# Moving VectorE's copy of a transposed half behind eight multiplies, in a fused recurrent, attention and expert kernel

## What was changed

In `vector_round`, the wait for the second transposed bank and VectorE's copy of it to zT (signal zsT_hi) move from ahead of the eight multiplies of `scaled` to behind them. No instruction is added or removed.

```diff
--- before.py
+++ after.py
@@ -1904,11 +1904,11 @@
                 dve.wait_ge(C.sem, C.n)
             C.link(dve.tensor_tensor_reduce(out=M.dump_dve[:, :], in0=z[:, q, :], in1=M.ff_rows[:, D:], scale=1.0, scalar=M.bias_square[:, :],
                                             op0=ALU.mult, op1=ALU.add, accum_out=S[:, 9, q:q + 1]))
-        dve.wait_ge(*at("zsT_ps", b, 2))
-        up(dve.tensor_copy(M.zT[:, 1, :], bank(1)), "zsT_hi")
         if heads:
             for q in range(NQ):
                 scaled(b + 1, q)
+        dve.wait_ge(*at("zsT_ps", b, 2))
+        up(dve.tensor_copy(M.zT[:, 1, :], bank(1)), "zsT_hi")
     if front:
 
         def linear_outputs(q):
```

## The computation

```python
def plin(x, w, b):
    return expmap0(logmap0(x) @ w + b)
def _to_heads(p):
    t = logmap0(p).reshape(B, S, H, HD) * (BETA_H / BETA_N)
    return expmap0(jnp.transpose(t, (0, 2, 1, 3)))
...
q = _to_heads(plin(xm, w_q, b_q))
k = _to_heads(plin(xm, w_k, b_k))
v = _to_heads(plin(xm, w_v, b_v))
qt, kt, vt = (logmap0(q), logmap0(k), logmap0(v))
...
x = mobius_add(residual, expmap0(attn_t))
residual = x
xn = layer_norm(logmap0(x))
xm = expmap0(xn * (1 + sc_mlp) + sh_mlp)
ff = plin(plin(xm, w_f1, b_f1), w_f2, b_f2)
ff_t = g_mlp * logmap0(ff)
return mobius_add(residual, expmap0(ff_t))
```

## The kernel as it stood

| | |
|---|---|
| time, median of 3 (lowest to highest) | 2326.94 us (2326.86 to 2327.87) |
| profiled execution: time / span | 2326.94 us / 2325.2 us |
| mean granted TensorE clock | 0.993 |
| TensorE matmul busy | 2204.3 us (95%) |
| VectorE busy | 1580.7 us (68%) |
| ScalarE busy | 1258.4 us (54%) |
| GpSimd busy | 560.5 us (24%) |

### Its profile

One profiled execution on the slowest core, in us unless ns is written; L12 is line 12 of the kernel. 1 busy time (PEld: TensorE's weight loads), 2 busy tenths in 40 slices (PEclk: granted clock), 3 DMA queues, 4 the chain that ended last, 5 costly groups with the idle time before them and its releaser, 6 DMA issues. The chain is left out here.

```text
span 2325.2 us, 94850 instructions
## 1 busy us (share of the span) xinstructions
PE 2204.3 (95%) x39004; PEld 1452.3 (62%) x39004; DVE 1580.7 (68%) x7316; ACT 1258.4 (54%) x4381; POOL 560.5 (24%) x1178
## 2 busy tenths in 40 slices
PE   8899999999999999999988699999999999999999
PEld 6677777777777777777743256464646556464666
DVE  5777777777777777777757685765747476674520
ACT  4555555555555555555565665657565564656432
POOL 0222222242222422224223031222213131221100
PEclk9999999999999999999999799999999999999999
DMA  4111111101001000010010110303030020302020
GB/s 120 36 38 32 38 40 34 45 25 32 29 22 36 23 27 26 23 36 20 22 70 1 53 70 1 132 1 132 1 132 1 30 103 1 132 1 105 0 87 9
DMA packets 51874, 102.64 MB, mean 44 GB/s; under 512 B 10468, under 2 KB 33380, under 8 KB 47348
## 3 DMA queue, kind: packets, MB, share of 16 engines
q1 hardware_dynamic: 48036, 94.06, 11.8%
q10 hardware_dynamic: 3408, 2.52, 0.4%
HBM read 75.53 MB, written 21.04 MB: 42 GB/s over the span
## 5 line engine op out<-in xcount | busy, mean ns | idle before, releaser
L135 PE MATMUL psFI<-wh,Hs 128*8 128x128 f32 (+3 forms) x8192 | 324.7, 276 | 60.4 <-DVE Hs L250 47.2
L135 PE MATMUL psOR<-wh,RH 128*16 128x128 f32 (+3 forms) x8320 | 321.4, 272 | 2.0 <-ACT RH L338 2.0
L135 PEld LDWEIGHTS psFI<-wh,Hs 128*8 128x8 f32 (+3 forms) x8192 | 182.4, 99 | 178.6 <-DVE Hs L250 178.6
L2054 ACT ACTIVATE pexp<-bank 128x1024 f32<-128x1024 f32 x256 | 244.3, 1023 | 35.3 <-PE bank L1384 35.1
L338 ACT ACTIVATE RH<-RT 128x16 f32<-128x16 f32 x512 | 110.8, 216 | 261.3 <-DVE RT L254 261.3
L1262 PE MATMUL bank<-x3T,ew 128*128 128x512 f32 x512 | 238.7, 593 | 0.0
L234 DVE STREAM_TRANSPOSE FIT<-psFI 128x128 f32<-128x128 f32 x512 | 162.0, 316 | 101.4 <-PE psFI L135 98.8
L329 ACT ACTIVATE sFI<-FIT 128x32 f32<-128x32 f32 x512 | 118.6, 232 | 200.7 <-DVE FIT L234 195.7
L135 PEld LDWEIGHTS psOR<-wh,RH 128*16 128x16 f32 (+1 forms) x8320 | 205.7, 104 | 4.4 <-ACT RH L338 3.7
L135 PE MATMUL psG<-wh,Hs 128*8 128x64 f32 (+3 forms) x8192 | 208.3, 219 | 0.0
L1276 PE MATMUL bank<-ew,hidden 128*128 128x256 f32 x864 | 201.0, 379 | 0.0
(11 more groups left out here) (366 smaller groups left out, 4225.9 us busy)
## 6 DMA issues: line engine op xcount, KB each, us to landing
ew<-in_ew SPq DMA_DIRECT2D x32, 1024.0 KB, 9.2
qkv_scratch<-qkvr SPq DMA_DIRECT2D x31, 384.0 KB, 2.8
big<-qkv_scratch SPq DMA_DIRECT2D x7, 1536.0 KB, 7.9
XX<-in_xT SPq DMA_DIRECT2D x31, 256.0 KB, 2.8
x_scratch<-xr SPq DMA_DIRECT2D x32, 128.5 KB, 2.3
x<-x_scratch SPq DMA_DIRECT2D x8, 514.0 KB, 9.6
ada<-ada_scratch SPq DMA_DIRECT2D x8, 512.0 KB, 8.6
out_x<-x SPq DMA_DIRECT2D x7, 512.0 KB, 3.3
```

Source lines behind the costliest of these rows:

```text
L135: last = pe.matmul(bank[32 * j:32 * j + width, :], state(k), weights[:, k, j, cols], start=False, stop=k == KC - 1, tile_position=(0, 32 * ...
L2054: up(act.activation(M.pexp[:, n % 2, 2 * pr:2 * pr + 2, :], M.PS[pr][:, :, :], ACT.Exp, scale=1.0 / math.sqrt(HD)), "exps")
```

## Forecast, written ahead of the run

The prediction took TensorE to bound the kernel where the change acts: 12 us from six steady rounds and 2.8 us from the first, together 15 us, plus 3 to 4 us of clock, gave 2345.5 us, range 2339 to 2354.

## On the chip

Slower: a run takes 0.73% more time than it did.

| | before | with the change |
|---|---|---|
| time, median (lowest to highest) | 2327.4 us (2326.86 to 2328.58) | 2344.71 us (2342.88 to 2345.86) |
| ratio, 95% interval | | 1.0073 [1.0055, 1.0091] |
| profiled execution: time / span | 2326.94 / 2325.2 us | 2343.05 / 2341.3 us |
| TensorE matmul busy | 2204.3 us | 2207.2 us |
| VectorE busy | 1580.7 us | 1581.1 us |

The change costs 17.3 us by the medians, 0.73%. The engines did the same work: TensorE was busy 2.9 us longer, so most of the added time is idle time of TensorE.

The account below looks back on a forecast made before the run.

Parts of the forecast that it names:

- clock term: L1488 in steady rounds: four chances in ten that the gap drops the clock, under 2.6 us each; 3 to 4 us.
- What bounds the spot: At L1488 in steady rounds TensorE sets the pace; the copy to zT's upper half has 0.83 us of slack.
- The delay of a steady round, 2.0 us: Eight multiplies, 2.76 us, ahead of the copy start L1488 2.0 us later; six steady rounds give 12 us.
- Nothing gives the delay back: Attention part: TensorE's waits for exponentials (8.3 us) and VectorE's copies (4.9 us) move along, so swallow none of the delay.
- The first round, 2.8 us: TensorE already waits 2.57 us for the copy before L1488, so all 2.8 us of delay show there.

## Review

### Why the prediction was right in time and direction, and its clock term was not

The kernel runs in rounds; six of them, here called steady, have the multiplies and the work of the experts, and the first has the multiplies alone. L1488 is TensorE's product that reads both copied halves of zT.

The main cause: VectorE's copy of the second transposed bank was ready 0.83 us before TensorE needed it, and the change put 2.77 us of multiplies ahead of it. TensorE, which had no idle time at that place in the steady rounds, now waits 1.80 to 1.89 us for it in each of six rounds, and 5.26 instead of 2.57 us in the first. With the copy moved to ScalarE and the multiplies left in their new place the kernel took 2323.25 us instead of about 2344, and L1488 started without a wait in every steady round; that shows that the late copy is all of the cost.

**What bounds the spot: right.** The forecast read from the timeline before that TensorE's matmuls ran without a break into L1488 and that the copy had 0.83 us of slack. With only two multiplies (0.75 us in their trace) ahead of the copy, L1488 still started without a wait and the kernel took 1.2 us more, with an interval that holds no change; with four (1.42 us), TensorE waited 0.46 us a round and the kernel took 5.9 us more. Nothing but the part beyond the slack is paid.

**The delay of a steady round, 2.0 us: right.** The forecast put 2.76 us of multiplies ahead of the copy and kept its length and the 0.14 us until TensorE starts. The rounds became 2.0 us longer, 134.1 against 132.0 us from one L1488 to the next. That VectorE works strictly in its order carries this sum: TensorE's transposes had been done for more than 2 us when the copy started at 1537.33 us. By the Trainium skill, "TensorE: Matmul & The Clock Gate", section "Architectural detail: the array is 16× 32×32, not 1× 128×128", VectorE and ScalarE are strict first-in, first-out engines; the trace agrees for VectorE, since the copy began only behind the eight multiplies.

**Nothing gives the delay back: right.** The forecast named one way out, that TensorE's later waits for ScalarE's exponentials would swallow the delay. They read 8.3 us before and 8.3 us after. These engines are fed by TensorE and move along with it. The wait for VectorE's copies in the attention part went from 4.9 to 4.5 us, 0.4 us out of 16.

**The first round, 2.8 us: right in kind, too high.** The forecast took L1488's length there as fixed. The wait grew by 2.7 us as forecast, but L1488 itself then took 8.77 us instead of 9.61, as fewer of its matmuls ran at the 1.2 GHz level. Some 20 us later about 0.6 us was lost again: the transposes of the next batch (L1369) ran at the low level for longer, and the last 24 of them took 2.12 us instead of 1.51. That left 2.4 us in one trace; in a second one, with L1488 at 8.52 us, 2.0 us were left. With the copy late in the first round alone the kernel took 2.5 us more.

**The clock term, 3 to 4 us: the step that missed.** The forecast gave the gap in each steady round four chances in ten of bringing the clock down, by the only gap of such a length at hand, that of the first round, where L1488 had lost 2.6 us. Six rounds at four in ten and 2.6 us are 6.2 us, so 3 to 4 us meant a price of 1.3 to 1.7 us, for which it named no row. Measured: L1488 took 7.10 to 7.11 us in all twelve steady rounds of two profiled executions, against 7.03 before, and the granted clock stayed at 1.00. The term was zero there. In the first round TensorE had just run in short pieces with waits between them, and in the steady rounds it comes out of matmuls without a break; that this is what sets the two gaps apart is a reading of the traces, and no run tried it. With eight more multiplies ahead of the copy TensorE waited 5.46 us, and then the clock did fall in all six, for 2.5 us each. By the Trainium skill, "TensorE: Matmul & The Clock Gate", section "What's actually happening", the clock has two levels, 1.2 and 2.4 GHz; the windows agree where they lie wholly on one side, at 0.50 and at 1.00.

Without that term the forecast's own sum is 15 us, about 2342 us. One set of executions had a median of 2344.71 us and another 2342.54 us, 17.3 and 15.5 us over before. The gaps explain 14.0 to 14.4 us: one profiled execution was 13.9 us longer than before, the other 16.1 us, of which 1.6 us arose ahead of the place of the change. Whether the remaining 1 to 3 us of the medians are such offsets or a clock lost in executions that no profile caught stays open. That 2345.5 us came so close to the first set is in part luck: 3 to 4 us of it stand for a cause that did not occur in the profiles.

### What to carry to other kernels

Before an instruction is moved on an engine that works in order, read two numbers: when its result is ready and when the bounding engine asks for it. What is put ahead of it is free up to the difference, less the time until the bounding engine starts behind it, and what goes beyond is paid in every repetition: here 2.76 us against 0.83 us of slack less 0.14 us, six times over, and against no slack in a seventh round. Work whose reader is far away belongs behind the copy that feeds the bounding engine, or the copy belongs on an engine that stands idle there: ScalarE sat idle for 5.25 us ahead of its own copy, did both in 1.1 us, and made the kernel 3.5 us faster than it was before. That gain over the old kernel arose in the first round, where TensorE had waited for the copy: it waited 1.15 us instead of 2.57, and L1488 took 7.11 us instead of 9.61, as the clock stayed up.

### What the runs showed of the hardware that was not expected

- The length of a wait alone did not tell what it costs in clock. In the steady rounds, behind matmuls without a break, waits of 0.46 and 1.80 us left the granted clock at 1.00; waits of 5.46 us brought it to 0.50 six times of six, and it fell 3.2 to 4.6 us into them. In the first round, behind transposes in short pieces, 1.15 us passed without a fall (L1488 took 7.11 us), while in the kernel before the clock fell only 0.8 us into the wait (9.61 us). With two multiplies ahead of the copy and the same short pieces it fell 3.2 us into the wait. So the work just before does not tell it alone either; what sets the moment was not tried. Windows of the first round, in the kernel before (the wait starts at 1279.44 us) and with two multiplies ahead of the copy (it starts at 1280.42 us):

```profile
1280.00:1281.00 1.00, 0.00 (x0) 0.00 (x0) 0.72 (x3) 0.00 (x0) 0.00 (x0) 0.62 0.00 0
1281.00:1282.00 1.00, 0.00 (x0) 0.02 (x1) 1.00 (x4) 0.00 (x0) 0.00 (x0) 0.50 0.00 0
```

```profile
1282.00:1283.00 1.00, 0.00 (x0) 0.00 (x0) 1.00 (x5) 0.39 (x1) 0.00 (x0) 1.00 0.00 0
1283.00:1284.00 1.00, 0.34 (x1) 0.37 (x2) 1.00 (x3) 0.87 (x3) 0.00 (x0) 0.79 0.00 0
```

- A longer wait in the first round did not make L1488 slower: after waits of 2.57, 3.24, 3.91 and 8.92 us it took 9.61, 8.76, 10.09 and 9.29 us, and after 5.25 to 5.26 us, in three executions, 8.77, 8.52 and 8.87 us. The time at the low level did not grow with the wait.
